# Squares of the reciprocal roots taken by GpSimd, between parts of its sign change of the weights

## The edit

ScalarE no longer takes the half square of the root; GpSimd takes the whole square, as a product of the root with itself, and the factors absorb the difference (the gains are multiplied by -0.5 where they were by -1, and 1.5 becomes 3.0). GpSimd's sign change becomes twelve parts of 12 modes (128 x 384 elements), one after the square of each chunk from chunk 4 on, in the normalisations of the layers; only the first weights of all have their signs changed in one instruction. For this the weights of an octet's first layer are loaded during the last layer of the octet before, and the very first weights are loaded ahead of the first pixels. In the cut part the semaphore `half_square_done` is renamed `root_squared`.

```diff
@@ -175,7 +175,7 @@
         @block.vector
         def _(dve):
             dve.wait_ge(tables_in, 32)
-            dve.tensor_scalar(q("gain"), q("gain"), -1.0, None, ALU.mult).then_inc(negated, 1)
+            dve.tensor_scalar(q("gain"), q("gain"), -0.5, None, ALU.mult).then_inc(negated, 1)
             dve.wait_ge(negated, 1)
             dve.tensor_scalar(fc1g[:, :], q("fc1"), q("gain")[:, LAYERS:NORMS], None, ALU.mult)
 
@@ -244,11 +244,11 @@
...
@@ -311,9 +311,9 @@
                 sp.dma_start(ZW[:, :, :], din["pix"][bass.ds(octet, 1), :, :, :].rearrange("a p t n -> (a p) t n")).then_inc(pix_in, 16)
 
             def transfers(octet, after):
-                with sp.Fori(0, LAYERS) as layer:
-                    sp.wait_ge(mix_mm, (octet * LAYERS + layer) * 2 + 1)
-                    sp.dma_start(WS[:, :, :], din["spec"][bass.ds(layer, 1), :, :].rearrange("a p (m n) -> p (a m) n", n=2 * CH)).then_inc(weights_in, 16)
+                for layer in range(LAYERS):
+                    sp.wait_ge(mix_mm, (octet * LAYERS + layer) * 2 + 3)
+                    load_weights((layer + 1) % LAYERS)
                 sp.wait_ge(u_mm, (octet + 1) * (LAYERS * 8))
                 load_pixels(after)
                 for g in range(TILES):
@@ -326,19 +326,46 @@
                 sp.wait_ge(out_sent, (octet + 1) * (16 * OUT_DMAS))
                 sp.sem_inc(out_free, 1)
 
+            def load_weights(layer):
+                sp.dma_start(WS[:, :, :], din["spec"][layer, :, :].rearrange("p (m n) -> p m n", n=2 * CH)).then_inc(weights_in, 16)
+
+            sp.wait_ge(mix_mm, 1)
+            load_weights(0)
             load_pixels(0)
             if n_oct > 1:
                 with sp.Fori(0, n_oct - 1) as octet:
                     transfers(octet, octet + 1)
             transfers(n_oct - 1, n_oct - 1)
             sp.wait_ge(text_sent, 64)
+            sp.wait_ge(weights_in, 16 * (n_oct * LAYERS + 1))
 
         @block.gpsimd
         def _(pool):
 
-            with pool.Fori(0, n_oct * LAYERS) as it:
-                pool.wait_ge(weights_in, it * 16 + 16)
-                pool.tensor_tensor(WS[:, :, 0:CH], WS[:, :, 0:CH], t("sign").unsqueeze(2).broadcast_to([P, MODES * MODES, CH]), ALU.mult).then_inc(weights_signed, 1)
+            def sign(first, count):
+                modes = slice(first, first + count)
+                return pool.tensor_tensor(WS[:, modes, 0:CH], WS[:, modes, 0:CH], t("sign").unsqueeze(2).broadcast_to([P, count, CH]), ALU.mult)
+
+            def square_roots(n, next_layer=None):
+
+                for c in range(NCH):
+                    pool.wait_ge(root_done, n * NCH + c + 1)
+                    pool.tensor_tensor(SQ[:, c % YB, :], RS[:, c % YB, :], RS[:, c % YB, :], ALU.mult).then_inc(root_squared, 1)
+                    if next_layer is not None and c >= SIGN_FROM:
+                        if c == SIGN_FROM:
+                            pool.wait_ge(weights_in, next_layer * 16 + 16)
+                        part = sign(SIGN_MODES * (c - SIGN_FROM), SIGN_MODES)
+                        if c == NCH - 1:
+                            part.then_inc(weights_signed, 1)
+
+            SIGN_FROM = 4
+            SIGN_MODES = MODES * MODES // (NCH - SIGN_FROM)
+            pool.wait_ge(weights_in, 16)
+            sign(0, MODES * MODES).then_inc(weights_signed, 1)
+            with pool.Fori(0, n_oct) as octet:
+                square_roots(octet * NORMS)
+                with pool.Fori(0, LAYERS) as layer:
+                    square_roots(octet * NORMS + 1 + layer, octet * LAYERS + layer + 1)
 
         @block.tensor
         def _(pe):
@@ -518,8 +545,6 @@
                         v = c - LAG
                         act.wait_ge(var_done, n * NCH + v + 1)
                         act.activation(RS[:, v % YB, :], PS[:, YB + v % VB, :], ACT.Abs_reciprocal_sqrt, bias=epsb[:, 0:1]).then_inc(root_done, 1)
-                        act.wait_ge(root_done, n * NCH + v + 1)
-                        act.activation(SQ[:, v % YB, :], RS[:, v % YB, :], ACT.Square, bias=epsb[:, 1:2], scale=0.5 ** 0.5).then_inc(half_square_done, 1)
                     for k in range(HALVES):
                         if FINISH_AT[k] == c and func is not None:
                             finish(k)
@@ -578,14 +603,14 @@
                         dve.wait_ge(root_done, n * NCH + c + 1)
                         dve.scalar_tensor_tensor(out=pixels(ZT, c), in0=of_bank(PS[:, c % YB, :]), scalar=vecs[:, 0:1],
                                                  in1=of_bank(RS[:, c % YB, :]), op0=ALU.add, op1=ALU.mult).then_inc(scaled, 1)
-                        dve.wait_ge(half_square_done, n * NCH + c + 1)
+                        dve.wait_ge(root_squared, n * NCH + c + 1)
                         dve.scalar_tensor_tensor(out=SQ[:, c % YB, :], in0=PS[:, YB + c % VB, :], scalar=LN_EPS,
                                                  in1=SQ[:, c % YB, :], op0=ALU.add, op1=ALU.mult).then_inc(corrected, 1)
                     if c >= 1:
                         v = c - 1
                         dve.wait_ge(corrected, n * NCH + v + 1)
                         z = pixels(ZT, v)
-                        dve.scalar_tensor_tensor(out=z, in0=of_bank(SQ[:, v % YB, :]), scalar=1.5, in1=z, op0=ALU.subtract, op1=ALU.mult).then_inc(norm_done, 1)
+                        dve.scalar_tensor_tensor(out=z, in0=of_bank(SQ[:, v % YB, :]), scalar=3.0, in1=z, op0=ALU.subtract, op1=ALU.mult).then_inc(norm_done, 1)
                     for k in range(HALVES):
                         if TURN_AT[k] == c and it is not None:
                             turn(k)
```

More of the change, by code:

```diff
@@ L246, in operator @@
         (pix_in, pix_step, pix_split, weights_in, weights_signed, prepared, octet_free, out_free, vecs_ready, conv_ready, y_done, sq_done, var_done, root_done,
-         half_square_done, scaled, corrected, norm_done, z_done, turned, u_mm, u_kept, v_mm, v_kept, mix_mm, passed,
+         root_squared, scaled, corrected, norm_done, z_done, turned, u_mm, u_kept, v_mm, v_kept, mix_mm, passed,
          mix_kept, mix_kept_other, y_turned, t_mm, t_kept, t_kept_other, tt_mm, tt_kept_even, tt_kept_odd,
@@ L250, in operator @@
              "pix_in pix_step pix_split weights_in weights_signed prepared octet_free out_free vecs_ready conv_ready y_done sq_done var_done root_done "
-             "half_square_done scaled corrected norm_done z_done turned u_mm u_kept v_mm v_kept mix_mm passed "
+             "root_squared scaled corrected norm_done z_done turned u_mm u_kept v_mm v_kept mix_mm passed "
              "mix_kept mix_kept_other y_turned t_mm t_kept t_kept_other tt_mm tt_kept_even tt_kept_odd "
```

## The computation

```python
def spectral_conv(x, w1, w2):
    x_ft = jnp.fft.rfft2(x)
    out_ft = jnp.zeros((b, w1.shape[1], h, w // 2 + 1), dtype=x_ft.dtype)
    out_ft = out_ft.at[:, :, :M1, :M2].set(jnp.einsum('bixy,ioxy->boxy', x_ft[:, :, :M1, :M2], w1))
    out_ft = out_ft.at[:, :, -M1:, :M2].set(jnp.einsum('bixy,ioxy->boxy', x_ft[:, :, -M1:, :M2], w2))
    return jnp.fft.irfft2(out_ft, s=(h, w))
h = layer_norm(x @ fc0_w + fc0_b, ln0_g, ln0_b)            # 64 images of 64 x 64, 32 channels
h = jnp.transpose(h, (0, 3, 1, 2))
for i in range(LAYERS):                                     # 4 layers, 12 x 12 modes
    x1 = spectral_conv(h, w1r[i] + 1j * w1i[i], w2r[i] + 1j * w2i[i])
    x2 = jnp.einsum('bchw,oc->bohw', h, conv_w[i]) + conv_b[i][None, :, None, None]
    h = jnp.transpose(x1 + x2, (0, 2, 3, 1))
    h = layer_norm(h, ln_g[i], ln_b[i])
    if i < LAYERS - 1:
        h = gelu(h)
    h = jnp.transpose(h, (0, 3, 1, 2))
h = gelu(jnp.transpose(h, (0, 2, 3, 1)) @ fc1_w + fc1_b)
h = gelu(h @ fc2_w + fc2_b) @ fc3_w + fc3_b
...
# then, on the tokens of all images and the text: global attention, a mixture of experts,
# head attention and a second mixture, each after a layer norm (not touched by the change)
```

## Where the time went without the edit

| | |
|---|---|
| median of three runs | 6938.66 us (6928.13 to 6945.73) |
| the profiled execution | 6937.53 us |
| its span | 6935.3 us |
| TensorE, matmul busy | 5645.6 us (81%) |
| VectorE busy | 3498.9 us (50%) |
| ScalarE busy | 3734.1 us (54%) |
| GpSimd busy | 252.1 us (4%) |
| ScalarE's half square, L522 | 640 of 722 ns, 462.1 us |
| VectorE L579, L582, L588 | 640 each of 748, 689 and 755 ns |
| GpSimd's sign change, L341 | 32 of 7873 ns, 251.9 us |
| mean granted TensorE clock | 0.865 |

### Profiler output for the unedited kernel

The page is one execution under the profiler, slowest core; times in us unless marked ns, Lnnn a source line. Parts: engine busy times, 40 slices in busy tenths (PEclk is TensorE's granted clock), DMA queues, the critical chain, the costliest instruction groups (busy, mean ns, idle before and its releaser), DMA issues. The chain is left out here.

```text
span 6935.3 us, 145786 instructions
## 1 busy us (share of the span) xinstructions
PE 5645.6 (81%) x59858; PEld 3593.8 (52%) x59858; DVE 3498.9 (50%) x5030; ACT 3734.1 (54%) x6328; POOL 252.1 (4%) x36
## 2 busy tenths in 40 slices
PE   4887897887887987987987885899999945998477
PEld 2673672672772772772763762333333322998222
DVE  6656656656557557557557555100000055555565
ACT  2555555646646546547447445666666633444243
POOL 0000000000000000000000000000000000000000
PEclk9888888888888888888888888999999977777699
DMA  2011010110110110110110111000000000000000
GB/s 92 29 53 49 36 53 35 51 53 29 56 53 29 56 53 29 56 54 29 56 54 29 56 54 32 1 2 2 2 2 2 2 1 1 5 5 11 8 1 14
DMA packets 31672, 214.47 MB, mean 31 GB/s; under 512 B 20145, under 2 KB 24753, under 8 KB 25521
## 3 DMA queue, kind: packets, MB, share of 16 engines
q1 hardware_dynamic: 30960, 204.29, 7.6%
HBM read 198.61 MB, written 6.93 MB: 30 GB/s over the span
## 5 line engine op out<-in xcount | busy, mean ns | idle before, releaser
L1071 ACT ACTIVATE E<-att_ps 128x512 f32<-128x512 f32 x1278 | 750.3, 593 | 353.8 <-PE att_ps L1022 353.6
L357 PE MATMUL PS<-SQ,tab 128*128 128x512 f32 x1280 | 748.2, 675 | 182.2 <-ACT SQ L516 96.1
L455 PE MATMUL PS<-tab,TT 96*128 96x128 f32 x4096 | 791.2, 274 | 0.0
L454 PE MATMUL PS<-Z,conv_now 128*128 128x128 f32 x4096 | 790.0, 274 | 0.0
L454 PEld LDWEIGHTS PS<-Z,conv_now 128*128 128x128 f32 x4096 | 650.5, 190 | 200.1 <-issue 192.4
L1034 PE MATMUL att_ps<-E,X 64*64 64x512 f32 x5112 | 726.1, 607 | 24.8 <-ACT E L1071 18.2
L1022 PE MATMUL att_ps<-queries,XP 64*64 64x512 f32 x5112 | 726.0, 597 | 24.3 <-ACT E L1071 12.4
L579 DVE SCALAR_TENSOR_TENSOR Z<-PS,vecs_now,RS 128x512 f32<-128x512 f32 x640 | 478.6, 748 | 501.4 <-ACT RS L520 500.1
L455 PEld LDWEIGHTS PS<-tab,TT 96*128 96x128 f32 x4096 | 620.0, 191 | 0.0
L516 ACT ACTIVATE SQ<-PS,vecs_now 128x512 f32<-128x512 f32 x640 | 434.2, 681 | 254.3 <-PE PS L455 204.9
L291 ACT COPY Y<-PS 128x288 f32<-128x288 f32 x64 | 42.1, 658 | 894.7 <-PE PS L415 894.7
(11 more groups left out here) (270 smaller groups left out, 8403.2 us busy)
## 6 DMA issues: line engine op xcount, KB each, us to landing
WS<-in_spec SPq DMA_DIRECT2D x32, 4608.0 KB, 14.5
ZW<-in_pix SPq DMA_DIRECT2D x9, 4096.0 KB, 13.4
tpr<-in_tokprm SPq DMA_DIRECT2D x1, 2779.0 KB, 9.4
result<-H SPq DMA_DIRECT2D x1, 2240.0 KB, 12.0
hid<-in_txt SPq DMA_DIRECT2D x4, 308.0 KB, 3.9
att<-mha_of SPq DMA_DIRECT2D x64, 17.8 KB
att<-mha_of SPq DMA_DIRECT2D x64, 17.5 KB
hid<-TT SPq DMA_DIRECT2D x64, 16.0 KB
```

The costliest lines, as they stand in the source:

```text
L357: pe.matmul(PS[:, YB + v % VB, :], t("mean"), SQ[:, v % YB, :], start=True, stop=True).then_inc(var_done, 1)
L454: pe.matmul(block, conv[:, :], pixels(ZT, c)[:, HBLK * k:HBLK * k + HBLK, :], start=True, stop=False)
L455: mm = pe.matmul(block, TT[0:HBLK * KRI, g, 4 * j + k, :], table, start=False, stop=True)
L1071: act.activation(E[:, j % 4, :], ps[:, j % 4, :], ACT.Exp, accum_out=SUM[:, j, bass.ds(n, 1)]).then_inc(weighed, 1)
```

## Timing with the edit

Change in run time: +0.24%.

The changed kernel takes 6945.95 us (median of 19 runs, 6936.99 to 6961.54) against 6928.02 us (19 runs) for the kernel before on the same chips: the ratio is 1.0024, with a 95% interval of 1.0017 to 1.0032. It is slower by a quarter of a per cent.

A forecast was written before the change was run, and what follows sets the result against it. TensorE was taken to pace the layers' normalisations (2.64 us a chunk), VectorE's three operations their drains. Terms -47 + 4 + 19 + 12 = -12 us gave 6927 us, with 6885 to 6985 us in 8 of 10 cases.

The forecast's parts named there:

- The passes that blocked VectorE: Octets' first normalisations: GpSimd's full sign pass blocks VectorE's multiply, losing 6.8 us; in parts within layers, seven octets give back 47 us.
- The start: Kernel start: weights load before pixels, so the 11.3 us between their landings become a delay, less octet 0's 7.5 us: +4 us.
- The layers: Layers' drains: squares and sign parts exclude the multiply, stretching up to five chunks by 0.2 to 0.4 us; 0.6 us net each, +19 us.
- The first normalisations: Eight first normalisations: GpSimd's squares can collide with VectorE's multiply, 0.1 us for each of 128 chunks: +12 us.
- The estimate of the square: GpSimd, by its sign pass's rate of 7.87 us for 4608 elements: a square 0.87 us, a twelfth of the sign change 0.66 us.
- The strongest way to the other side: Squares meet the multiply at most chunks: 0.5 us per first chunk, 1.5 us a layer, about 7007 us; slower had 0.28.

## Looking back

### Why the prediction was wrong

**Main cause of the outcome.** The kernel got slower by 0.24% (6945.95 us against 6928.02 us) because the squares on GpSimd take back, in the eight first normalisations and in the ends of the layers, more than the split of the sign change frees. With the squares alone put back on ScalarE the kernel took 6894.96 us, 0.994 of the kernel before (6939.81 us beside it); with them on GpSimd it takes 1.0024. In the profiled executions they cost 35.5 us in the first normalisations (40.6 us each against 36.2 us) and, together with the parts of the sign change, 21 us in the layers, against 45 us freed.

**The passes that blocked VectorE (forecast -47 us): right.** GpSimd's whole sign change used to stop VectorE's multiply of two SBUF tiles for 6.8 us in seven octets. With the squares on ScalarE and the sign change in parts, the seven first normalisations take 253.3 us instead of 297.9 us: -44.6 us. The Trainium skill, SBUF — State Buffer, section "SBUF: two separate sides", says that GpSimd and a VectorE operation with two SBUF inputs, or in a two-port mode, take a common pair of ports by an exclusive lock for a whole instruction. The traces agree: the multiply took 7.45 us and a float32 to bfloat16 cast 7.97 us beside the 7.87 us pass (no row shows in which mode the cast ran), while operations with one input in PSUM kept their 0.7 us.

**The start (forecast +4 us): right.** The first weights now load ahead of the first pixels, and the first normalisation starts 3.0 us later.

**The layers (forecast +19 us): right in size.** Squares and parts were expected to stretch the last chunks of each of the 32 layers, by 0.6 us net. The layers' normalisations got 33.1 us longer and what follows them 12.4 us shorter: +20.7 us. In the last chunks a chunk takes 2.23 us instead of 1.86 to 1.91 us, since the part of the sign change holds GpSimd until the multiply has begun and the next square waits for it. Either alone is nearly free: with the sign change whole and ahead of a layer's first root, a GELU layer's normalisation takes 44.7 us, with the squares on ScalarE 44.4 us, with squares and parts on GpSimd 45.2 us, and 44.2 us before; all 32 layers with what follows them then take within 3 us of what they took before. Here the meeting itself is the cost: with GpSimd squaring into a spare tile that no chunk waits for, and the parts between, the last chunks still take 2.23 us.

**The first normalisations (forecast +12 us): this step failed.** The prediction took 0.1 us for each of the 128 chunks, as chance meetings of GpSimd's square and VectorE's multiply (12.8 us, entered as 12). Measured were 35.5 us, 0.28 us a chunk. They aren't chance: they come back in every pair of chunks, at a place where nothing absorbs them. ScalarE's Square of a chunk waits for the multiply of five chunks earlier, since it writes the same buffer, and ScalarE's root of two chunks earlier stands behind that Square. So multiply, Square, root, GpSimd's square, product and multiply make a closed chain, 4.88 us for two chunks in the trace, 2.44 us a chunk, where squares on ScalarE left 1.91 us. In this chain a multiply holds the square up for 0.28 us, and the next square holds a multiply up for 0.81 us. Without these two the chain would be 3.79 us, 1.90 us a chunk; by this estimate nearly all of the loss is the two meetings, and hardly any of it the square's own length (1.04 us against 0.72 us on ScalarE).

The runs show that a meeting costs by the order in which the two start. With GpSimd squaring into a spare tile that no chunk waits for, the steady chunks didn't meet and took 1.91 us, and a first normalisation 37.2 us. With eight buffers instead of five, so that the Square no longer waits for the multiply, it took 37.7 us on the mean. In six of these octets (36.1 to 37.7 us) the square soon started behind the multiply, waited 0.26 us and delayed nothing: 1.86 us a chunk. In the other two (39.7 us) it kept starting just before the multiply, which lasted 1.06 or 1.48 us, and a chunk took 2.45 us with VectorE never idle. So the chain of five buffers isn't needed for the loss; it fixes the order in which the meetings cost. Two runs took the exclusion away by keeping an operand of the multiply in PSUM. They had 41.4 us on the mean, but they put TensorE into the chain, whose granted clock fell in part of the octets; where it stayed at 0.97 or more they took 39.8 and 39.9 us, 4.41 and 4.53 us for two chunks. No run takes the exclusion away and changes nothing else, so its share of the 4.88 us, 1.09 us, stays an estimate.

**The estimate of the square.** By the rate of the 4608 elements it was put at 0.87 us; it took 1.04 us, and a part 0.82 us instead of 0.66 us. Small, but the square's 0.17 us stand in the closed chain.

**The strongest way to the other side was the right one.** It was named as squares meeting the multiply at most chunks, priced at 0.5 us a chunk and 1.5 us a layer, and it came with 0.28 us a chunk and 0.65 us a layer, about half of its price, which was enough. With 35.5 us in place of 12 us and 21 us in place of 19 us, the forecast's sum of -12 us becomes about +13 us (-47 + 4 + 21 + 35.5); the medians differ by 17.9 us.

### What to carry to other kernels

Before an operation moves to an idle engine, follow the buffers and not only the engines: list which operation gives back the buffer that the first operation of a later chunk waits for, add up that closed chain with the new durations, and compare the sum per chunk with the busiest engine; a chain that was hidden behind it (1.86 to 1.91 us here) shows as soon as one of its links grows, here by two meetings of 1.09 us in all. Where two engines shut each other out, look in the trace which of the two starts first: with eight buffers a square that started 0.11 us before the multiply held it up for 0.8 us, and one that started 0.27 us behind it waited and delayed nothing. More buffers help where they let the square start behind the multiply: three more of 2 KB per partition brought the first normalisation from 40.6 to 37.7 us on the mean, but not in two of the eight octets. Long GpSimd instructions belong where VectorE reads no two SBUF tiles: the 7.87 us pass cost 6.8 us in a normalisation and nothing between the weights' landing and the first root.

### What the runs showed of the hardware that was not expected

- GpSimd's product of two float32 operands (in the sign change one of them a factor broadcast along the row) took 0.82 us for 384, 1.04 us for 512 and 7.87 us for 4608 elements per partition: 1.67 ns an element ((7.87 - 1.04) / 4096) and some 0.19 us besides, so that a pass cut into twelve costs 9.9 us instead of 7.9 us.
- While GpSimd worked, VectorE's multiply with both inputs in SBUF was held up to the end of GpSimd's instruction, and GpSimd's square to the end of the multiply, whichever began later: 1.48 us in place of 0.67 us, and up to 1.49 us in place of 1.04 us. With one of the multiply's inputs in PSUM it kept 674 to 685 ns.
- VectorE's operation that writes its result into PSUM in place cost the same as into SBUF (698 against 689 ns).
- TensorE's granted clock fell to the lower of its two levels (1.2 GHz) where it had to wait for the last multiply: 0.99 and then 0.50 in two neighbouring stretches of 11.0 and 11.5 us, with a wait of 4.19 us at their border (the run with the product in PSUM).
